# Constants, first reads and the clearing of buffers at the start of a two-layer transformer kernel with experts

## The diff under test

- VectorE instead of GpSimd makes the constants `zero_rows` and `key_rows`, ahead of everything else on that engine. `Vp[0]` is cleared at the start and `Vp[1]` later, each by GpSimd.
- `z_written`, `part_ready` and `rest_ready` become one semaphore for each side (queries, keys). The first reads of `QO` and `KO` come in pieces of 2, 2 and 4 heads for each half, queries as soon as their own side is written.
- `max_rows(sp, 0, 0)` is issued ahead of the constants of the buffers 1 and 2; `rows_set` is one semaphore for each buffer, and unit u waits for its own. The loads of x of sequence 2, the projection's and the FFN's weights come earlier in SyncE's order.
- All 24 leading maxima follow each other on VectorE and TensorE, behind `statistics(2)` and the value bias; `setup_pool`, `dequantize` and the mask table move ahead on GpSimd.
- `x_places` is cleared by two DMAs, one after each of units 0 and 1, from an SBUF image of four experts with the indices in place, and `y_tokens` by two DMAs with runs of 8 rows. The image shares its SBUF with `places`, `y_sb` and `places_T`.

```diff
-        places = [sb(f"places{i}", [P, JE, D]) for i in range(2)]
...
+        expert_io = sb("expert_io", [P, 6 * PLACES])
+        places, y_sb = ([expert_io[:, n * PLACES:(n + 1) * PLACES].rearrange("p (j d) -> p j d", d=D)
+                         for n in range(first, first + 2)] for first in (0, 2))
+        places_T = [expert_io[:, n * PLACES:(n + 1) * PLACES] for n in range(4, 6)]
+
+        N_FILL = E // 2 * JE * ROW
+        fill = expert_io[:, 0:N_FILL]
+        fill_zero = expert_io[:, N_FILL:N_FILL + 8 * D]
...
-        places_T = [sb(f"places_T{i}", [P, PLACES]) for i in range(2)]
-        y_sb = [sb(f"y_sb{i}", [P, JE, D]) for i in range(2)]
-        zero_f = sb("zero_f", [P, ROW])
-        empty = sb("empty", [P, E * JE, 2])
...
-        rows_set = sem("rows_set")
+        rows_made = sem("rows_made")
+        rows_set = [sem(f"rows_set{i}") for i in range(3)]
...
-        z_written = sem("z_written")
-        first_rows = sem("first_rows")
...
+        z_written = [sem(f"z_written{side}") for side in range(2)]
+        first_rows = [sem(f"first_rows{i}") for i in range(2)]
...
-        Z_WRITES, M_DMAS = 6, 2
+
+        Z_WRITES, M_DMAS = 3, 2
...
-        def empty_places(sp):
-            sp.wait_ge(empty_ready, 2)
-            dst = x_places[0:N_PLACES].rearrange("(e p j) d -> p e j d", p=P, j=JE)
-            for e in range(E):
-                sp.dma_start(dst[:, e, :, 0:D], zero_f[:, 0:D].unsqueeze(1).to_broadcast([P, JE, D])).then_inc(emptied, 16)
-                sp.dma_start(dst[:, e, :, D:ROW], empty[:, e * JE:(e + 1) * JE, :]).then_inc(emptied, 16)
-            for k in range(2):
-                sp.dma_start(y_tokens[k * T:(k + 1) * T].rearrange("(p n) d -> p n d", p=P),
-                             zero_f[:, 0:D].unsqueeze(1).to_broadcast([P, T // P, D])).then_inc(emptied, 16)
-
-        N_EMPTIED = 16 * (2 * E + 2)
+        def empty_places(sp, part):
+
+            sp.wait_ge(empty_ready, part + 1)
+            if part == 0:
+                for k in range(2):
+                    sp.dma_start(y_tokens[k * T:(k + 1) * T].rearrange("(p m n) d -> p m (n d)", p=P, n=8),
+                                 fill_zero.unsqueeze(1).to_broadcast([P, T // P // 8, 8 * D])).then_inc(emptied, 16)
+            first = part * (E // 2) * PLACES
+            sp.dma_start(x_places[first:first + E // 2 * PLACES].rearrange("(e p j) d -> p e (j d)", p=P, j=JE),
+                         fill.rearrange("p (e n) -> p e n", e=E // 2)).then_inc(emptied, 16)
+
+        N_EMPTIED = 16 * 4
...
-            sp.wait_ge(z_written, 16 * Z_WRITES * (p + 1))
             if p >= 3:
                 sp.wait_ge(exp_done, 32 * (p - 2))
-            src = [z_dram[p % 2][side].rearrange("s (d h) t -> (s d) h t", h=H) for side in range(2)]
-            if p == 0:
-
-                for a, landed in ((0, first_rows), (4, qk_rows[0])):
-                    for half in range(2):
-                        for side, t in ((0, QO), (1, KO)):
-                            sp.dma_start(t[0][64 * half:64 * half + PROD_ROWS, a:a + 4],
-                                         src[side][:, 8 * half + a:8 * half + a + 4, :]).then_inc(landed, 16)
-            else:
+            for half in range(2):
+                for side, t in ((0, QO), (1, KO)):
+                    if half == 0:
+                        sp.wait_ge(z_written[side], 16 * Z_WRITES * (p + 1))
+                    src = z_dram[p % 2][side].rearrange("s (d h) t -> (s d) h t", h=H)
+                    sp.dma_start(t[p % 3][64 * half:64 * half + PROD_ROWS],
+                                 src[:, 8 * half:8 * half + 8, :]).then_inc(qk_rows[p % 3], 16)
+
+        def first_reads(sp):
+
+            for side, a, n, landed in ((0, 0, 2, first_rows[0]), (0, 2, 2, first_rows[1]), (1, 0, 2, first_rows[0]),
+                                       (1, 2, 2, first_rows[1]), (0, 4, 4, qk_rows[0]), (1, 4, 4, qk_rows[0])):
+                sp.wait_ge(z_written[side], 16 * Z_WRITES)
+                src = z_dram[0][side].rearrange("s (d h) t -> (s d) h t", h=H)
                 for half in range(2):
-                    for side, t in ((0, QO), (1, KO)):
-                        sp.dma_start(t[p % 3][64 * half:64 * half + PROD_ROWS],
-                                     src[side][:, 8 * half:8 * half + 8, :]).then_inc(qk_rows[p % 3], 16)
+                    sp.dma_start((QO, KO)[side][0][64 * half:64 * half + PROD_ROWS, a:a + n],
+                                 src[:, 8 * half + a:8 * half + a + n, :]).then_inc(landed, 16)
...
-            if u == 0:
-                empty_places(sp)
+            if u < 2:
+                empty_places(sp, u)
...
-                eng.wait_ge(z_written, 16 * Z_WRITES * p)
-            eng.tensor_copy(part[0][:, side, :], f).then_inc(part_ready, 1)
-            eng.wait_ge(part_ready, base + 1)
-            eng.tensor_tensor(f, f, part[0][:, side, :], ALU.subtract).then_inc(rest_ready, 1)
-            eng.wait_ge(rest_ready, k + 1)
-            eng.tensor_copy(part[1][:, side, :], f).then_inc(part_ready, 1)
-            eng.wait_ge(part_ready, base + 2)
-            eng.tensor_tensor(part[2][:, side, :], f, part[1][:, side, :], ALU.subtract).then_inc(part_ready, 1)
+                eng.wait_ge(z_written[side], 16 * Z_WRITES * p)
...
-                dequantize(pool)
-                empty_setup_pool(pool)
-            if u == 1:
-                pool.wait_ge(loaded, N_LOAD)
-                pool.wait_ge(consts, N_CONST)
-                scale_q(pool, 1).then_inc(ready, 1)
-                mask_table(pool, masks)
+            if u < 2:
+                empty_setup_pool(pool, u)
...
+            if u == 0:
+                pool.wait_ge(loaded, N_LOAD)
+                pool.wait_ge(consts, N_CONST)
+                scale_q(pool, 1).then_inc(ready, 1)
+                mask_table(pool, masks)
...
-                    pe.wait_ge(first_rows, 16 * 4)
+                    pe.wait_ge(first_rows[0], 16 * 4)
                 else:
                     pe.wait_ge(qk_rows[u % 3], reads_of(u))
                 if B <= u < B + 3:
                     pe.wait_ge(mask_rows, 32 * (u - B + 1))
+            if q == PAIRS_U // 4:
+                pe.wait_ge(first_rows[1], 16 * 4)
...
+            if u < 3:
+                pe.wait_ge(rows_set[u], 16 * N_ROW_DMAS)
...
-            if p == 0:
-                dve.wait_ge(cleared, N_CLEARED)
+            if p < 2:
+                dve.wait_ge(cleared, N_CLEARED * (p + 1))
...
-        def rows_setup_pool(pool):
-            pool.memset(zero_rows[:], 0.0).then_inc(consts, 1)
-            pool.memset(key_rows[:], 1.0).then_inc(consts, 1)
-            pool.wait_ge(consts, N_IDENT + 2)
-            pool.tensor_copy(key_rows[0:NB].rearrange("p (c b t) -> p c b t", c=H, b=NB),
-                             ident[0:NB, 0:NB].unsqueeze(1).unsqueeze(3).to_broadcast([NB, H, NB, 4])).then_inc(
-                                 consts, 1)
-
-        N_IDENT, N_ROWS, N_CONST, N_CLEARED = 4, 7, 18, 6
-
-        def values_setup_pool(pool):
-            for v in Vp:
-                pool.memset(v[:], 0.0).then_inc(cleared, 1)
-            pool.wait_ge(cleared, 2)
-            for v in Vp:
-                for c in range(2):
-                    pool.memset(v[:].rearrange("p t (ri c j) f -> p c (t ri) j f", c=2, j=2)[
-                        :, c, :, :, 16 + c:17 + c], 1.0).then_inc(cleared, 1)
+        def rows_setup(dve):
+            dve.memset(zero_rows[:], 0.0).then_inc(rows_made, 1)
+            dve.memset(key_rows[:], 1.0).then_inc(rows_made, 1)
+            dve.wait_ge(rows_made, 2)
+            dve.wait_ge(consts, N_IDENT)
+            dve.tensor_copy(key_rows[0:NB].rearrange("p (c b t) -> p c b t", c=H, b=NB),
+                            ident[0:NB, 0:NB].unsqueeze(1).unsqueeze(3).to_broadcast([NB, H, NB, 4])).then_inc(
+                                rows_made, 1)
+
+        N_IDENT, N_CONST, N_CLEARED = 4, 15, 3
+
+        def values_setup_pool(pool, i):
+            v = Vp[i]
+            pool.memset(v[:], 0.0).then_inc(cleared, 1)
+            pool.wait_ge(cleared, N_CLEARED * i + 1)
+            for c in range(2):
+                pool.memset(v[:].rearrange("p t (ri c j) f -> p c (t ri) j f", c=2, j=2)[
+                    :, c, :, :, 16 + c:17 + c], 1.0).then_inc(cleared, 1)
...
-        def empty_setup_pool(pool):
-            pool.memset(zero_f[:], 0.0).then_inc(empty_ready, 1)
-            pool.memset(empty[:], 0.0).then_inc(pool_setup, 1)
-            pool.wait_ge(pool_setup, 5)
-            pool.iota(empty[:].bitcast(I32).rearrange("p (e j) c -> p e j c", j=JE)[:, :, :, 0],
-                      pattern=[[PLACES, E], [1, JE]], base=2 * T, channel_multiplier=JE).then_inc(empty_ready, 1)
+        def empty_setup_pool(pool, part):
+            if part == 0:
+                pool.memset(expert_io[:, 0:N_FILL + 8 * D], 0.0).then_inc(pool_setup, 1)
+                pool.wait_ge(pool_setup, 5)
+            else:
```

(100 more changed lines are left out.)

## The computation

```python
x = L0_attn_x
xn = _layernorm(x, axis=-1)
x = x + _L0_attn_ref(xn, ...) + _L0_ffn_ref(xn, ...)
xn = _layernorm(x, axis=-1)
x = x + _L1_attn_ref(xn, ...) + _L1_ffn_ref(xn, ...)
...
# attention: 16 heads of 8 dims over 512 tokens
scores = jnp.einsum('bhqe,bhke->bhqk', q, k) * scale
attn = jax.nn.softmax(scores, axis=-1)
out = jnp.einsum('bhqk,bhke->bhqe', attn, v)
...
# experts, capacity 1.25 * T / E
top_p, top_i = jax.lax.top_k(probs, K)
for e in range(E):
    g = jax.nn.silu(xf @ gate_proj_w[e].T)
    u = xf @ up_proj_w[e].T
    y = g * u @ down_proj_w[e].T
    out = out + comb[:, e:e + 1] * y
```

## Where the time went without the edit

| | before |
|---|---|
| median of 3 runs | 556.64 us |
| profiled execution, own time | 560.18 us |
| its span | 558.2 us |
| PE busy | 456.9 us (82%) |
| DVE busy | 401.1 us (72%) |
| ACT busy | 328.4 us (59%) |
| POOL busy | 260.8 us (47%) |

### One profiled run, no edit

One profiled execution on the slowest core, in us unless ns is written; L12 is line 12 of the kernel. 1 busy time (PEld: TensorE's weight loads), 2 busy tenths in 40 slices (PEclk: granted clock), 3 DMA queues, 4 the chain that ended last, 5 costly groups with the idle time before them and its releaser, 6 DMA issues.

```text
span 558.2 us, 9308 instructions
## 1 busy us (share of the span) xinstructions
PE 456.9 (82%) x3394; PEld 170.5 (31%) x3394; DVE 401.1 (72%) x535; ACT 328.4 (59%) x422; POOL 260.8 (47%) x502
## 2 busy tenths in 40 slices
PE   3165298989798899889988988898799999999952
PEld 2011022223332243224322422232135444555511
DVE  3589479987588879886898698779877877723304
ACT  2100267677357766776676567767776676667560
POOL 6525039104843537377728775786210333063240
PEclk9755599999799999999999999999999999999995
DMA  1698964589970045153615363445650111010018
GB/s 52 177 203 135 123 225 143 86 87 105 243 140 4 1 122 56 18 65 130 69 12 68 129 69 32 57 143 70 77 99 26 49 47 50 1 44 26 20 43 216
DMA packets 156511, 48.28 MB, mean 86 GB/s; under 512 B 115170, under 2 KB 153586, under 8 KB 155634
## 3 DMA queue, kind: packets, MB, share of 16 engines
q1 hardware_dynamic: 154162, 42.93, 43.1%
q0 software_dynamic: 2304, 4.76, 2.6%
HBM read 22.81 MB, written 23.14 MB: 82 GB/s over the span
## 4 chain that ended last, share of the span: by engine, by line
PE 48%; DVE 12%; SPq 11%; issue 10%; ACT 9%; DMA 7%; POOL 2%; POOLq 0%; ACTq 0%; DVEq 0%
PE ps L749 12%; PE ps L733 8%; PE ps L718 6%; ACT PT L946 6%; DVE mx L1098 5%; PE ps L788 3%; PE ps L796 3%; SPq L338 2%; PE ps L771 2%; DMA QO<-mT 2%; PE ps L789 2%; PE ps L681 2%; SPq L420 2%; PE ps L811 1%; PE ps L772 1%
## 5 line engine op out<-in xcount | busy, mean ns | idle before, releaser
L1098 DVE TENSOR_REDUCE mx<-ps 128x2 f32<-128x1024 f32 x256 | 309.5, 1222 | 86.4 <-PE ps L718 78.0
L946 ACT ACTIVATE PT<-ps 128x1024 f32<-128x1024 f32 x256 | 258.3, 1025 | 135.6 <-PE ps L733 126.6
L749 PE MATMUL ps<-PT,Vp 128*32 128x512 f32 x1024 | 138.1, 611 | 5.4 <-ACT PT L946 4.4
L718 PE MATMUL ps<-KO,QO 48*128 48x512 bf16 (+1 forms) x512 | 104.3, 407 | 45.4 <-ACT PT L946 22.0
L733 PE MATMUL ps<-QO,KO 59*128 59x512 bf16 x512 | 100.5, 391 | 13.7 <-DMA QO<-mT 13.7
L507 POOL DMA_INDIRECT y_tokens<-y_sb,meta x40 | 38.5, 963 | 71.6 <-ACT y_sb L978 48.4
L733 PEld LDWEIGHTS ps<-QO,KO 59*128 59x128 bf16 x512 | 24.6, 93 | 151.9 <-issue 96.3
L532 POOL CAST mp<-mx 128x32 bf16<-128x32 f32 x16 | 3.4, 214 | 100.1 <-DVE mx L1098 95.9
L718 PEld LDWEIGHTS ps<-KO,QO 48*128 48x128 bf16 (+1 forms) x512 | 25.5, 96 | 77.5 <-ACT PT L946 38.3
L1119 DVE SCALAR_TENSOR_TENSOR th<-th,ps 128x320 f32<-128x320 f32 (+1 forms) x44 | 23.8, 541 | 35.2 <-ACT th L962 29.4
L496 POOL DMA_INDIRECT x_places<-xe,place_i x32 | 31.9, 995 | 21.9 <-ACT PT L946 15.8
(11 more groups left out here) (167 smaller groups left out, 477.8 us busy)
## 6 DMA issues: line engine op xcount, KB each, us to landing
z<-part SPq DMA_DIRECT2D x16, 384.0 KB
z<-part SPq DMA_DIRECT2D x16, 256.0 KB
QO<-z SPq DMA_DIRECT2D x64, 48.0 KB
KO<-z SPq DMA_DIRECT2D x64, 48.0 KB
x_places<-zero_f SPq DMA_DIRECT2D x8, 320.0 KB, 10.0
places<-x_places SPq DMA_DIRECT2D x8, 320.0 KB, 3.6
QO<-z SPq DMA_DIRECT2D x6, 384.0 KB
KO<-z SPq DMA_DIRECT2D x6, 384.0 KB
```

The source lines that it names most:

```text
L718: mm = pe.matmul(ps[:, 2 * pair + half, :], rows_of(QO[u % 3], half, 2 * s + jj, rows, (qt, qt + 1)), rows_of(KO[u % 3], half, 2 * s + jj, ...
L749: last = pe.matmul(ps[32 * g:32 * g + 32, PV_BANK, :], Vp[u % 2][:, k, head(s, g), :], PT[:, (2 * t + g % 2) % 4, g // 2, :], start=(s % 2 ...
L946: act.activation(PT[:, e % 4], ps[:, 2 * pair:2 * pair + 2, :], ACT.Exp).then_inc(exp_done, 1)
L1098: dve.tensor_reduce(mx[:, a, qt, col:col + 5:4], ps[:, 2 * pair:2 * pair + 2, :], AX_X, ALU.max, negate=True).then_inc(max_read, 1)
```

## Measured

The kernel now needs 2.6% less time.

The changed kernel takes 543.79 us (median of 4, 542.70 to 544.65) against 556.49 us for the kernel before (4 runs, 555.80 to 560.81): a ratio of 0.9738, with a 95% interval of 0.9702 to 0.9774. In a later set of runs it took 544.78 us against 554.71 us, a ratio of 0.9826 (0.9807 to 0.9846). So the gain is 12.7 us in one set and 9.9 us in the other. The profiled execution of the changed kernel took 544.03 us, with a span of 542.0 us. One of the four timed runs took 560.81 us as well, while the 16 timed in later sets lie between 553.2 and 557.2 us.

What follows compares the result with a forecast made beforehand. The prediction took a chain of transfers and VectorE's maxima, not TensorE, to bound the kernel at the start; 12.5 + 3.5 - 2 = 14 us of gain led to 542.6 us, with a range of 535 to 550 us.

Steps and rivals of the forecast that it cites:

- A VectorE cast beside GpSimd's clearing of Vp: At the start, a 3.56 us query cast runs during GpSimd's 3.55 us clearing; moving that clearing should return about 3 us.
- Earlier, smaller first reads: Query reads before the keys are written, and smaller first pieces, should shorten the 5.50 us read and its lead-up by about 2 us.
- The start of the scores at about 53 us, 12.5 us earlier: Maxima read at about 53 us, rows landed at 52 to 54 us: first score matmul moves from 65.7 to about 53 us.
- The clearing in longer transfers: In unit 1 TensorE stood 3.9 us behind the clearing of the places; longer transfers in two units should return 3.5 us.
- The second maxima rows of unit 0 behind the weights: In SyncE's order these rows now come sooner after the large weight loads, set as a loss of 2 us.
- The way to the other side: Unit 1's traffic and FFN weights keep the maxima rows late; GpSimd's wait for weights before the split adds 2 us: 559 us.

## Looking back

### Why the total came near the forecast and some of its terms did not

The main cause of the faster kernel is the start of the scores. The first score matmul starts at 50.0 to 50.3 us in place of 64.7 to 65.7 us, and after unit 0 the two kernels run at nearly the same pace: in the usual executions 409.4 us pass before from the residual that ends unit 0 to the end of the span, and 408.2 and 408.8 us after.

The largest part of the earlier start is that the first maxima rows no longer stand behind the eight transfers of constants for two later buffers. From the copy of these maxima to the first score matmul it took 13.0 and 13.8 us in the two traces of the kernel before and 4.6 us in both of the changed one. With only these rows put back behind the constants it was 12.7 us, the scores started at 58.2 us and the kernel took 548.8 us in place of 543.8 to 544.8 us. With only that order changed in the kernel before, together with the one semaphore for each buffer that it needs, it was 5.1 us, the start was at 56.7 us and the kernel took 551.3 us beside 555.3 us. So the order alone is worth 4 to 5 us in the changed kernel and 4 us in the kernel before; how the rest of the gain divides between the casts, the reads and the maxima is read from the traces.

The sum can be laid out from profiles. Against the second profile of the kernel before (its execution took 554.86 us, near the median), the two profiles of the changed kernel (542.49 and 544.03 us, beside medians of 544.78 and 543.79 us) give this:

- the start 14.4 and 14.7 us earlier (64.69 us against 50.29 and 49.96 us);
- from there to the residual that ends unit 0, 78.84 us before and 81.72 and 83.22 us after, so 2.9 and 4.4 us lost;
- 1.2 and 0.6 us gained in the rest.

That makes 12.7 and 10.9 us of span (552.9 us against 540.2 and 542.0 us).

The steps of the forecast, one by one:

- *A VectorE cast beside GpSimd's clearing of Vp, forecast to give back about 3 us.* The mechanism is right. The cast fell from 3.55 to 0.43 us. With the clearings put back, two casts were held for 1.80 and 1.49 us, the scores started 1.8 to 2.1 us later and the time was 546.3 us, 1.5 to 2.5 us above the changed kernel. What the forecast left out is that the clearing moved to another place where it meets a cast: the constants' cast at 2.43 us took 1.91 us beside a clearing of 1.80 us, and 0.42 us without it. That delayed the first statistics by 0.4 us. The Trainium skill, SBUF — State Buffer, section "Who interferes with whom", says that VectorE's copies and casts in a two-port mode and GpSimd share a pair of ports, which the first one holds for its whole instruction while the other stands still. The traces agree: GpSimd's clearing starts first each time, the casts end 0.3 us behind it, and the reductions of the maxima, which read PSUM, went on at one in 1.14 us while the other Vp was cleared at 29.61 us.
- *Earlier, smaller first reads, about 2 us.* Right in direction and undersized. The maxima start 4.6 to 5.2 us earlier, of which about 2 us are the casts; the other 2.5 to 3.4 us are the reads and what stood before them. How much of that is the smaller pieces and how much the start ahead of the keys was not tried apart.
- *The leading maxima without a break.* The forecast gave this part of the change no term. The maxima were copied 20.55 us after the first reduction in place of 21.92 us, since VectorE no longer stops for statistics and a bias between them: 1.4 us, read from the traces; it was not run alone.
- *The start of the scores at about 53 us, 12.5 us earlier.* Undersized: it was 14.4 to 15.8 us. The forecast let the scores wait until VectorE had read all 24 leading maxima, which by its own terms comes to 58.65 - 3 - 2 = 53.65 us. But the rows were there, and the first score matmuls ran while VectorE was reading the last of these maxima (49.96 and 52.13 us). Part of this is early in name only: from the first score matmul to the issue of the second rows it took 20.3 us in both traces of the kernel before and 21.5 to 22.1 us in those of the changed one. In that stretch TensorE waited 1.0 us for VectorE, which it did not before, and its granted clock stayed at 0.50 for 7.4 and 8.7 us from the first score matmul in place of 6.1 us; no run took these two apart.
- *The clearing in longer transfers, 3.5 us.* This step failed. It was sized by a wait of 3.9 us in one profiled execution, which took 560.18 us where the median was 556.49 us. A second profile of the same kernel had 0.8 us there, and with the old clearing put back into the changed kernel the time was 544.1 us beside 544.8 us. All that comes behind unit 0, this clearing with it, gained 0.6 to 1.2 us against the second profile. In usual executions the 18 transfers are off the path that sets the end.
- *The second maxima rows of unit 0 behind the weights, a loss of 2 us.* The mechanism is right: from the issue of these rows to that of the next ones it took 31.2 and 29.1 us in the two traces of the changed kernel and 28.0 us in both of the kernel before, so 3.2 and 1.1 us were lost. With the three weight transfers issued behind these rows it was 28.0 us, and the kernel took 541.3 us in place of 544.8 us. These 3.5 us are more than the stretch explains, and where the rest comes from stays open.
- *The way to the other side*, that unit 1's traffic and the FFN weights hold up the first rows, did not come: the scores were released by VectorE, and GpSimd had waited 1.98 us for the weights and still had 4.22 us of idle time ahead of the split.

So that the total came near is in part luck. The forecast of 14 us had 1.9 to 2.2 us too little for the start, 2.3 to 2.9 us too much for the clearing and 0.9 to 2.4 us too little for what is given back in unit 0; this leads to the 12.7 and 10.9 us of the profiles. The medians differ by 12.7 us in one set and 9.9 us in the other.

What stays open is why the kernel before had a long wait behind the clearing in one execution. Its issue of the 18 transfers took 27 us there and about 24 us in the others, and no run forced the longer case. One timed run of 560.81 us without a trace may be another such case.

### What to carry to other kernels

Put what the next stage waits for ahead of what a later buffer needs, on the queue and in the semaphores: with the first maxima rows ahead of two later buffers' constants the scores started about 8 us earlier. One semaphore for all three buffers would, by the order of the waits (it was not run), have held the start until the last constants landed. When a start moves earlier, look for the next small transfer that now falls behind a large one; here it gave back 1.1 to 3.2 us by the traces, and issuing the weights behind it made the kernel 3.5 us faster. And a wait in one profile is worth what it shows only if that execution took the median time; with 560.2 beside 556.5 us it should be profiled again before a term is sized by it. The wait of 3.9 us was 0.8 us in the next profile.

### What the runs showed of the hardware

- A VectorE cast from f32 to bf16 in SBUF that starts while a GpSimd memset in SBUF is under way ended 0.3 us behind that memset: it took 1.91 us beside a memset of 1.80 us (0.42 us without it), 1.80 us beside 1.80 us, and 3.55 us beside two memsets of 3.55 us together (0.43 us without them). A `TENSOR_TENSOR` with two SBUF inputs kept its 0.69 us beside such a memset. The Trainium skill, SBUF — State Buffer, section "Who interferes with whom", says that such an instruction contends only with GpSimd instructions that read SBUF, and here the trace agrees.
- A small transfer waited for what was queued ahead: the 24 KB of maxima rows landed 10.1 to 11.4 us after their issue behind eight transfers of constants, and within 4.5 us without them. The Trainium skill, DMA: Bandwidth & Descriptors, section "Two DMAs through the same engine are not ordered", says that the descriptors of one queue start in order on each DMA engine; the trace agrees with that. Issue itself took longer as more was queued: of the eight transfers of constants in the kernel before, that of `zero_rows` took SyncE 0.72 us at first and 1.48 us at last, and that of `key_rows` 0.83 and 1.51 us.
- The clearing of `zero_rows` on VectorE ran as 8x256 uint32 in 0.27 us, where GpSimd took 0.52 us for 8x512 bf16.
